# Attention passes written out with constant waits; routing in three pieces and closing in two halves in the expert stage

## The chip, the cores and the metric

The kernel runs on one core of a Trainium2 chip. The metric is the device time of one execution in microseconds, lower is better; the time before is the median of three runs. The five engines of the core have instruction streams of their own and meet only at semaphores: TensorE (PE in the profile; its weight loads are PEld), VectorE (DVE), ScalarE (ACT), GpSimd (POOL) and SyncE (SP), which here issues all transfers.

## The reference

One transformer layer on an input of shape (2, 1024, 256), in float32:

```
x = layernorm(x + attention(x)); x = layernorm(x + ffn(x))
attention: 16 query heads, 4 key/value heads, head size 128
  y     = causal softmax(rope(q) rope(k)^T / sqrt(128)) v
  o_gla = gated linear attention: S = S * exp(logsigmoid(k)/16) + softmax(k) v^T,  o = softmax(q) S
  out   = (0.5 y + 0.5 o_gla) Wo
ffn: 8 experts of width 176, the two largest of softmax(x gate_w^T) weighted by their probabilities,
  y = sum_e comb_e * (silu(x w1_e^T) * (x w2_e^T)) w3_e^T, plus a shared expert of width 352
```

## The kernel before, in words

The kernel is two blocks of hand-ordered code, attention and experts. In both, every engine walks one common list of steps and issues its own part of each step; semaphores count what each engine has finished, and a wait names a semaphore and the count to reach. The order is written out by hand; there is no planner.

**Attention** (lines 249 to 900). The work is cut into units: one query head times four row tiles of 128 (two units per head and batch). Scores of a row go to one of two score banks in PSUM; VectorE adds the mask and takes the row maximum in one custom instruction (L799), ScalarE takes the exponential (L697), GpSimd normalises the row (L873), TensorE transposes the probabilities into a ring of three banks (L571) and adds the gated part on the diagonal (L577), VectorE or ScalarE moves the turned bank to SBUF, and TensorE multiplies it with the values (L586). Steps that prepare the next head or the next key/value head (projections, rotary terms, the gate, transposes at L468 and their split into a high and a low half) are woven in between; `SLOTS` and `START` hold this order. A body of 16 units handles two key/value heads (g = 0 and 1). It is run for two batches and two pairs of heads, that is four times. `walk` (L325) issues the start, then a loop over b and p, then a loop of one turn for the first pair of the last batch, then a tail written out with the steps that still have a use.

Within the loop a wait's count depends on b and p: `Tally.at` (L54) adds a register base that `enter_body` sets. Those waits are computed on the engine that waits. The first three ring steps of a body don't know who used the banks last, so they wait until all moves so far are done (L487, L488); later ones wait for the bank's own last user. SyncE has its own loops for the loads (L445 to L450). A semaphore `scores_seen` is raised ahead of every row maximum (L797), which gives the wait on the scores an instruction of its own.

**Experts** (lines 958 to 1348). The routed experts' rows and the shared expert's are laid side by side as 14 tiles of 128 hidden rows; tiles 0 to 2 are the shared expert's. The 2048 tokens are four blocks of 512. For a block and a tile, UP makes two products (a_bank, b_bank; 12 matmuls) and, for routed tiles, one matmul spreads the token's weight over the tile (c_bank, L1088); ScalarE takes silu of a_bank (L1188), VectorE multiplies (L1311, L1318), ScalarE and GpSimd split the product into high and low halves (L1192, L1343), and DOWN, two tiles later, adds 12 matmuls into y_bank. All numbers are split into a high and a low half; the weight lots are split during block 0 (UPW, DOWNW: high half by ScalarE, low half by VectorE for the first lots and by GpSimd for the others, L1336).

`expert_plan` is the common list. Its dictionary `beside` puts other steps between the tiles of block 0: the normalisation and transposes of blocks 1 to 3 (LN, X1), their gate logits (LOGITS: TensorE makes them, ScalarE copies them, BACK: TensorE transposes them back, VectorE copies), and the routing (ROUTE: maximum, exponential on ScalarE, sum, the two largest and their places, and the weights; once for block 0 and once for blocks 1 to 3 together). The two c_banks are handed on in the order of the list: each user waits until the user two places before has been read.

After each block the closing adds the residual, takes mean and deviation and normalises: FINISH for blocks 0 to 2, LAST for block 3. The block of VectorE begins with a wait on two small transfers (L1200), gate weights and the row of expert numbers (iota).

## Time and profile before

| | |
|---|---|
| median of three runs | 1410.62 us (1409.36 to 1411.41) |
| the profiled execution's own time | 1407.82 us |
| its span, first to last instruction | 1406.0 us |
| mean granted clock of TensorE | 0.98 |
| busy: TensorE, its weight loads | 1326.1 us (94%), 1100.0 us (78%) |
| busy: VectorE, ScalarE, GpSimd | 840.0, 793.5, 760.9 us (60%, 56%, 54%) |
| attention block | 0 to 1115 us |
| expert block | 1115 to 1406 us |

The span is shorter than the execution's time by what lies around the first and the last instruction. Busy time is a sum over stages with different limits, so the stretches have to be looked at one by one. The clock column is the share of full speed that TensorE was granted; 1.00 is 2.4 GHz and 0.50 is 1.2 GHz. Matmuls are pipelined: their ends are modelled, and a matmul may start before the modelled end of the one ahead of it.

### The profile page before, as it was taken

How to read it: one execution, taken by the hardware profiler on the slowest of the kernel's cores; microseconds unless marked ns; L12 is line 12 of the kernel's file. 1: busy time of each engine (PE TensorE's matmuls, PEld its weight loads, DVE VectorE, ACT ScalarE, POOL GpSimd, SP SyncE). 2: the span in 40 equal slices, each digit the busy share in tenths (PEclk: the TensorE clock that was granted, in tenths of full speed). 3: DMA queues.
4: the chain of work that ended last, by engine and by line, in shares of the span. 5: the costliest groups of instructions: out<-in, count | busy, mean ns of one | idle time of the engine just before them, and what ended most of it. 6: DMA issues, size and time to landing. Idle time of an engine off the chain costs nothing. (4 is left out here: it accounts for less than half of the span.)

```text
span 1406.0 us, 24349 instructions
## 1 busy us (share of the span) xinstructions
PE 1326.1 (94%) x8020; PEld 1100.0 (78%) x8020; DVE 840.0 (60%) x1871; ACT 793.5 (56%) x1964; POOL 760.9 (54%) x532
## 2 busy tenths in 40 slices
PE   6599999999999999999999999999999689999997
PEld 5478878877887788788878887887878467788886
DVE  2767676665757665857676767667675445333233
ACT  4477657565756575657566755766556244423232
POOL 0566556655756565756565656765665134524242
PEclk9799999999999999999999999999999899999999
DMA  6000001000000100000001000000002100000000
GB/s 183 0 17 16 9 3 44 16 9 8 12 16 9 38 24 1 9 16 16 8 2 46 16 8 1 9 1 9 1 9 106 55 1 1 16 1 16 1 16 15
DMA packets 22958, 27.53 MB, mean 20 GB/s; under 512 B 3488, under 2 KB 20128, under 8 KB 22448
## 3 DMA queue, kind: packets, MB, share of 16 engines
q1 hardware_dynamic: 22832, 25.93, 5.9%
q8 instruction: 69, 1.13, 0.4%
q14 instruction: 57, 0.47, 0.1%
HBM read 23.83 MB, written 2.10 MB: 18 GB/s over the span
## 5 line engine op out<-in xcount | busy, mean ns | idle before, releaser
L873 POOL TENSOR_TENSOR probs<-probs,row_rec 128x128 f32<-128x128 f32 (+7 forms) x256 | 328.5, 1294 | 257.0 <-DVE row_rec L804 256.9
L586 PE MATMUL o_bank<-pt,v 128*128 128x512 f32 (+3 forms) x768 | 290.3, 490 | 0.0
L697 ACT ACTIVATE probs<-s_bank,row_negmax 128x128 f32<-128x128 f32 (+7 forms) x256 | 189.5, 740 | 110.4 <-DVE row_negmax L799 109.9
L799 DVE CUSTOM_DVE_ANT_0 s_bank<-s_bank,causal 128x128 f32<-128x128 f32 (+7 forms) x256 | 194.5, 762 | 66.8 <-PE s_bank L558 63.9
L571 PE MATMUL ring<-ident,probs 128*128 128x128 f32 x1152 | 182.9, 276 | 5.8 <-DVE pt L809 4.5
L571 PEld LDWEIGHTS ring<-ident,probs 128*128 128x128 f32 x1152 | 142.9, 143 | 56.8 <-issue 35.5
L558 PE MATMUL s_bank<-k_th,q_th 128*128 128x512 f32 (+3 forms) x384 | 162.9, 424 | 3.8 <-ACT probs L697 2.2
L586 PEld LDWEIGHTS o_bank<-pt,v 128*128 128x128 f32 x768 | 129.2, 190 | 40.1 <-issue 26.9
L809 DVE TENSOR_TENSOR pt<-ring,tri 128x512 f32<-128x512 f32 (+3 forms) x256 | 117.5, 482 | 46.8 <-PE ring L577 45.8
L558 PE MATMUL s_bank<-k_tl,q_th 128*128 128x512 f32 (+3 forms) x384 | 134.8, 351 | 0.0
L558 PE MATMUL s_bank<-k_th,q_tl 128*128 128x512 f32 (+3 forms) x384 | 134.6, 351 | 0.0
L878 POOL TENSOR_TENSOR o_l<-o_raw,o_h 128x512 fp32r<-128x512 f32 x64 | 98.4, 1538 | 57.3 <-ACT o_h L713 56.2
L867 POOL TENSOR_TENSOR rope_sin<-q_room,sin_t 128x512 f32<-128x512 f32 x64 | 97.3, 1542 | 58.9 <-ACT pt L637 47.5
L1311 DVE TENSOR_TENSOR silu<-b_bank,silu 128x512 f32<-128x512 f32 x56 | 38.7, 691 | 143.8 <-PE b_bank L1082 129.9
L1343 POOL TENSOR_TENSOR hid_l<-hid,hid_h 128x512 fp32r<-128x512 f32 x44 | 56.6, 1287 | 125.0 <-ACT hid_h L1192 125.0
L637 ACT ACTIVATE pt<-ring 128x512 f32<-128x512 f32 x128 | 76.2, 595 | 76.6 <-PE ring L571 76.2
L633 ACT ACTIVATE q_soft<-q_room,q_negmax 128x128 f32<-128x128 f32 x256 | 99.9, 395 | 18.8 <-DVE q_rot L837 17.7
L577 PE MATMUL ring<-qg_t,kg_t 128*128 128x128 f32 x512 | 99.7, 279 | 0.0
L558 PEld LDWEIGHTS s_bank<-k_th,q_th 128*128 128x128 f32 x384 | 74.1, 193 | 23.5 <-issue 7.4
L1192 ACT ACTIVATE hid_h<-hid 128x512 fp32r<-128x512 f32 x44 | 27.9, 635 | 108.1 <-PE y_bank L1098 89.9
L558 PEld LDWEIGHTS s_bank<-k_tl,q_th 128*128 128x128 f32 x384 | 74.2, 193 | 14.8 <-issue 7.4
L606 PE MATMUL ring<-wo_h,o_h 128*128 128x256 f32 x256 | 81.9, 320 | 2.7 <-issue 2.7
(186 smaller groups left out, 3305.9 us busy)
## 6 DMA issues: line engine op xcount, KB each, us to landing
k_room<-_attn_hidden_states_dram SPq DMA_DIRECT2D x8, 512.0 KB, 4.5
wq_raw<-in_L_attn_Wq_dram SPq DMA_DIRECT2D x8, 512.0 KB, 3.8
wo_raw<-in_L_attn_Wo_dram SPq DMA_DIRECT2D x16, 256.0 KB, 2.7
xs<-_attn_hidden_states_dram SPq DMA_DIRECT2D x1, 2048.0 KB, 10.8
out_dram<-z SPq DMA_DIRECT2D x4, 512.0 KB, 2.9
q_room<-in_up_dram SPq DMA_DIRECT2D x1, 1792.0 KB, 7.0
k_room<-in_up_dram SPq DMA_DIRECT2D x1, 1792.0 KB, 11.6
down_raw<-in_down_dram SPq DMA_DIRECT2D x1, 1792.0 KB, 7.0
```

The costliest lines, as they stand in the source:

```text
L558: last = pe.matmul(dst[:, a:a + w], qs[h % 2][:, tile], ks[:, a:a + w], start=(k == 0), stop=(k == 2), skip_group_check=True)
L571: last = pe.matmul(dst[:, t * P:(t + 1) * P], probs[i][:, j * P:(j + 1) * P], ident[:, :], is_transpose=True, start=(t == first), stop=Tru ...
L577: last = pe.matmul(dst[:, first * P:(first + 1) * P], kg_t[g][:, j * P:(j + 1) * P], qg_t[h % 2][:, j * P:(j + 1) * P], start=False, stop= ...
L586: pe.matmul(o_bank[:, a:], v_sb[g][:, j, :], pt[:, n % RING, a:], start=(n == 0), stop=False, skip_group_check=True).then_inc(sems["pv"], 1)
L606: last = pe.matmul(bank[:, i * C:(i + 1) * C], o[:, h, (2 * r + i) * P:(2 * r + i + 1) * P], w[:, h, :], start=(k == 0), stop=(k == len(pa ...
L633: last = act.activation(dst[:, j, :], src[:, j, :], ACT.Exp, bias=neg_max[:, j:j + 1], accum_out=total[:, j:j + 1])
L697: act.activation(probs[i][:, :], s_bank[t % 2][:, 0:(i + 1) * P], ACT.Exp, scale=-1.0, bias=neg_max[:, i:i + 1], accum_out=row_sum[:, i:i ...
L799: dve.tensor_tensor_reduce(scores, scores, causal[:, T - (i + 1) * P:], -1.0, 3e38, ALU.add, ALU.min, neg_max[:, i:i + 1]).then_inc(sems[" ...
L809: dve.tensor_tensor(pt[:, n % RING, a:], bank[:, a:], tri[:, 0:QW - a], ALU.mult).then_inc(sems["ring_dve"], 1)
L867: pool.tensor_tensor(a[:, :, s], c[:, :, 1 - s], sin_t[:, :, :], ALU.mult).then_inc(sems[signal], 1)
L873: pool.tensor_tensor(probs[i][:, :], probs[i][:, :], row_rec[:, i:i + 1].to_broadcast([P, (i + 1) * P]), ALU.mult).then_inc(sems["norm"], 1)
L878: pool.tensor_tensor(o_l[part], o_raw[:, u, :], o_h[part].bitcast(F32), ALU.subtract).then_inc(sems["split_pool"], 1)
```

## The change

Attention: the loops of `walk` and of SyncE's loads are written out in Python, so that each of the four passes is code of its own and every wait names a constant. The tallies run through from the start and are not set anew, the ring's history and the other notes are kept from pass to pass, and `scores_seen` is gone.

Experts: BACK of blocks 1 to 3 moves to the slot after that of its LOGITS. ROUTE becomes three steps (maximum and subtraction; sum to the largest values; places and weights); for block 0 they follow one another, for blocks 1 to 3 they stand behind tiles 9, 10 and 11. VectorE's wait on the small transfers moves from the head of its block to the routing. The up weights' two transfers get a semaphore each. LAST is done in two halves of two row tiles, the first released after half of the last DOWN, each with a transfer of its own, and a square root of a constant is computed ahead of it.

The diff, cut to its core:

```diff
 class Tally:
-    def __init__(self, start, body):
-        self.start, self.body = start, body
+    def __init__(self):
         self.base, self.n = 1, 0
     def at(self, more=0):
-        return self.base + (self.n + more)
-    def enter_body(self, b, p):
-        self.base, self.n = b * (PAIRS * self.body) + p * self.body + (1 + self.start), 0
+        return self.base + self.n + more
...
             follow(start, 0, None)
-            with eng.Fori(0, B - 1) as b, eng.Fori(0, PAIRS) as p:
-                follow_body(b, p)
-            with eng.Fori(0, PAIRS - 1) as p:
-                follow_body(B - 1, p)
-            follow_body(B - 1, PAIRS - 1, tail)
+            for b in range(B):
+                for p in range(PAIRS):
+                    follow(tail if (b, p) == (B - 1, PAIRS - 1) else body, b, p)
...
                     if len(history) >= BANKS:
                         wait_at(*history[-BANKS])
-                    else:
-                        wait_at("ring_act", 0)
-                        wait_at("ring_dve", 0)
...
                     dve.wait_ge(sems["scores"], tally["row_max"].at(1))
-                    dve.sem_inc(scores_seen, 1)
...
-    beside = {3: [("DOWNW", 1), ("X1", 1), ("LN", 2), ("UPW", 5)], 4: [("LOGITS", 1), ("BACK", 1), ("UPW", 6)], 5: [("DOWNW", 2), ("X1", 2), ("UPW", 7)],
-              6: [("LOGITS", 2), ("BACK", 2), ("LN", 3), ("UPW", 8)], 7: [("DOWNW", 3), ("X1", 3), ("UPW", 9)],
-              8: [("LOGITS", 3), ("BACK", 3), ("UPW", 10)], 9: [("DOWNW", 4), ("ROUTE", 1), ("UPW", 11)], 10: [("UPW", 12)],
-              11: [("DOWNW", 5), ("UPW", 13)], 12: [("DOWNW", 6)]}
+    beside = {3: [("DOWNW", 1), ("X1", 1), ("LN", 2), ("UPW", 5)], 4: [("LOGITS", 1), ("UPW", 6)], 5: [("BACK", 1), ("DOWNW", 2), ("X1", 2), ("UPW", 7)],
+              6: [("LOGITS", 2), ("LN", 3), ("UPW", 8)], 7: [("BACK", 2), ("DOWNW", 3), ("X1", 3), ("UPW", 9)],
+              8: [("LOGITS", 3), ("UPW", 10)], 9: [("BACK", 3), ("DOWNW", 4), ("ROUTE", 1, 0), ("UPW", 11)], 10: [("ROUTE", 1, 1), ("UPW", 12)],
+              11: [("DOWNW", 5), ("ROUTE", 1, 2), ("UPW", 13)], 12: [("DOWNW", 6)]}
...
-                eng.wait_ge(in_up, 16 if step[1] < HALF_UP else 32)
+                eng.wait_ge(in_up[step[1] // HALF_UP], 16)
...
+                    if (i, k, j) == (NBLK - 1, MT - 1, 1):
+                        last.then_inc(S["half_down"], 1)
...
             dve.memset(eps[:, :], EPS).then_inc(S["eps_set"], 1)
-            dve.wait_ge(in_small, 32)
...
+                if name == "LAST":
+                    act.activation(warm[:, :], eps[:, 0:1], ACT.Sqrt).then_inc(S["warmed"], 1)
+                    for part in range(2):
+                        act.wait_ge(S["stat2"], reached[step]["stat2"] - 2 + 2 * part)
+                        act.activation(std[:, 2 * part:2 * part + 2], mv[:, 2 * part:2 * part + 2, 1], ACT.Sqrt, bias=eps[:, 0:1]).then_inc(S["dev2"], 1)
...
+                dve.wait_ge(S["half_down"], 1)
+                add_and_measure(0)
+                scale(0)
+                upto(dve, "down", ("DOWN", NBLK - 1, MT - 1))
+                add_and_measure(1)
+                scale(1)
...
                 if name == "ROUTE":
+                    dve.wait_ge(in_small, 32)
                     route(step)
```

`add_and_measure` adds the residual for two row tiles, takes their statistics and aggregates; `scale` waits for ScalarE's square root, takes the reciprocal and normalises the two tiles. SyncE sends each half when its two tiles are done.

## Rows read from the trace of the kernel before

**Rows 1.** The head of the page: span and instruction count.

```profile
span 1406.0 us, 24349 instructions
```

**Rows 2.** Windows: from:to, length, busy us of PE, PEld, DVE, ACT, POOL; PEclk, DMA.

```profile
76.25:347.46 271.21, 264.86 (x1637) 218.42 (x1637) 180.79 (x397) 172.07 (x455) 165.44 (x113) 0.99 0.05 15
347.46:614.75 267.29, 262.71 (x1638) 217.10 (x1637) 178.97 (x397) 170.91 (x449) 164.42 (x112) 0.99 0.05 15
614.75:879.87 265.12, 260.94 (x1637) 215.78 (x1638) 180.13 (x397) 170.96 (x449) 164.22 (x113) 1.00 0.05 15
...
1128.10:1207.40 79.30, 69.93 (x385) 55.52 (x384) 39.01 (x124) 37.77 (x64) 36.92 (x29) 1.00 0.00 1
```

**Rows 3.** Sequencer instructions by line: ns least/median/most, first and last start.

```profile
L346 PEldq COMPARE_BRANCH  x3: 67/83/3428, 339.1 to 609.8; - x3
...
L480 PEldq ALU_OP  x374: 32/32/42, 73.2 to 608.1; - x187
...
L797 DVEq EVENT_SEMAPHORE  x256: 21/21/1556, 54.2 to 1086.9; - x128
```

**Rows 4.** Timeline of TensorE around the jump: start us, length us, [idle before].

```profile
340.40 0.28 PE L606 MATMUL ring<-wo_l,o_h 128*128 128x256 f32 x1
340.51 0.28 PE L606 MATMUL ring<-wo_h,o_l 128*128 128x256 f32 x1
342.67 0.54 PE L558 MATMUL s_bank<-k_th,q_th 128*128 128x512 f32 x1 [1.88 <-ACT probs L697]
```

**Rows 5.** Windows of two stretches at half clock.

```profile
343.00:346.40 3.40, 3.40 (x12) 2.80 (x11) 1.04 (x2) 0.00 (x0) 1.97 (x2) 0.50 0.03 10
...
1114.40:1128.10 13.70, 5.48 (x16) 4.39 (x17) 6.49 (x31) 5.79 (x9) 2.16 (x2) 0.50 0.42 143
```

**Rows 6.** Waits of TensorE: us in total, times, longest us.

```profile
PE ring L468 <- DVE k_tl L741: 7.7, 7, 1.1
...
PE ring L571 <- DVE pt L809: 4.5, 8, 1.1
...
PE a_bank L1082 <- POOL up_l L1336: 3.4, 1, 3.4
...
PE c_bank L1126 <- ACT k_room L1170: 2.0, 2, 1.4
...
PE c_bank L1126 <- ACT q_room L1170: 1.4, 2, 0.7
...
PE y_bank L1098 <- POOL down_l L1336: 0.4, 1, 0.4
```

**Rows 7.** Timeline at the entry into the expert block.

```profile
1115.45 1.28 ACT L1142 ACT_TABLE_LOAD   x1 [8.80 <-PEq L253]
1115.53 0.06 DVE L1199 MEMSET eps<- 128x1 f32 x1 [0.36 <-PEq L253]
...
1117.57 1.17 DVE L1274 BATCH_NORM_AGGREGATE mv_all<-stats 128x2 f32<-128x6 f32 x16 [1.98 <-DMA iota<-in_iota_dram]
```

**Rows 8.** Timelines of VectorE, ScalarE and GpSimd around the routing of blocks 1 to 3.

```profile
1188.77 0.92 DVE L1232 MAX8 best<-prob 128x8 f32<-128x8 f32 x12
...
1193.36 0.68 DVE L1311 TENSOR_TENSOR silu<-b_bank,silu 128x512 f32<-128x512 f32 x1
...
1189.72 0.60 ACT L1188 ACTIVATE silu<-a_bank 128x512 f32<-128x512 f32 x1
...
1196.74 1.26 POOL L1336 TENSOR_TENSOR up_l<-k_room,up_h 128x512 fp32r<-128x512 f32 x1
```

**Rows 9.** Timeline of VectorE in the closing of the last block.

```profile
1397.63 1.22 DVE L1258 TENSOR_TENSOR z<-y_bank,xs 128x1024 f32<-128x1024 f32 x1 [4.11 <-PE y_bank L1098]
...
1401.08 0.18 DVE L1268 RECIPROCAL rstd<-std 128x4 f32<-128x4 f32 x1 [0.37 <-ACT std L1195]
```

**Rows 10.** Transfers: count, KB each, median us from issue to landing.

```profile
wo_raw<-in_L_attn_Wo_dram SPq DMA_DIRECT2D x16, 256.0 KB, 2.7
...
out_dram<-z SPq DMA_DIRECT2D x4, 512.0 KB, 2.9
```

More of the change, by code:

```diff
@@ L323, in quarters, with walk @@
             return bank[:, :].rearrange("p (i d) -> p i d", d=D)
-        def walk(eng, kind, handle, begin=lambda: None):
-            tally = {k: Tally(n_start.get(k, 0), n_body[k]) for k in n_body}
+        def walk(eng, kind, handle):
+            tally = {k: Tally() for k in n_body}
             def follow(plan, b, p):
-                begin()
                 for step in plan:
@@ L443, in loads @@
                         load_x(next_batch)
-            with sp.Fori(0, B - 1) as b:
-                with sp.Fori(0, PAIRS - 1) as p:
-                    loads(b, p, b, p * 2 + 2)
-                loads(b, PAIRS - 1, b + 1, 0)
-            with sp.Fori(0, PAIRS - 1) as p:
-                loads(B - 1, p, B - 1, p * 2 + 2)
+            for b in range(B):
+                for p in range(PAIRS):
+                    if p < PAIRS - 1:
+                        loads(b, p, b, p * 2 + 2)
+                    elif b < B - 1:
+                        loads(b, p, b + 1, 0)
             for g, kv, pair in ((0, KV - 2, 1), (0, KV - 1, 0), (1, KV - 1, 1)):
@@ L1065, in _ @@
                 sp.dma_start(out[i * QW:(i + 1) * QW, :].rearrange("(j p) c -> p j c", p=P), z[:, :, :]).then_inc(out_done, 16)
[L1066 to L1068 removed]
+            for part in range(2):
+                rows, tiles = slice((NBLK - 1) * QW + part * 2 * P, (NBLK - 1) * QW + (part + 1) * 2 * P), slice(2 * part, 2 * part + 2)
+                sp.wait_ge(S["last_ln"], 2 * part + 2)
+                sp.dma_start(out[rows, :].rearrange("(j p) c -> p j c", p=P), z[:, tiles, :]).then_inc(out_done, 16)
+            sp.wait_ge(out_done, 16 * (NBLK + 1))
         @block.tensor
@@ L1217, in rows @@
                     return t[:, part, :]
-                experts_row = iota[:, :].unsqueeze(1).to_broadcast([P, n, E])
-                upto(dve, "logits", ("BACK", 0 if step[1] == 0 else NBLK - 1))
-                dve.tensor_reduce(top[:, part], rows(logits), AX.X, ALU.max).then_inc(r, 1)
-                held(1)
-                dve.tensor_tensor(rows(prob), rows(logits), wide(top), ALU.subtract).then_inc(r, 1)
-                upto(dve, "expo", step)
-                dve.tensor_reduce(total[:, part], rows(prob), AX.X, ALU.add).then_inc(r, 1)
-                held(3)
-                dve.reciprocal(inv[:, part], total[:, part]).then_inc(r, 1)
-                held(4)
-                dve.tensor_tensor(rows(prob), rows(prob), wide(inv), ALU.mult).then_inc(r, 1)
-                held(5)
-                for j in range(part.start, part.stop):
-                    last = dve.max(best[:, j, :], prob[:, j, :])
-                last.then_inc(r, 1)
+                if step[2] == 0:
+                    upto(dve, "logits", ("BACK", 0 if step[1] == 0 else NBLK - 1))
+                    dve.tensor_reduce(top[:, part], rows(logits), AX.X, ALU.max).then_inc(r, 1)
+                    held(1)
+                    dve.tensor_tensor(rows(prob), rows(logits), wide(top), ALU.subtract).then_inc(r, 1)
+                    return
+                if step[2] == 1:
+                    upto(dve, "expo", ("ROUTE", step[1], 0))
+                    dve.tensor_reduce(total[:, part], rows(prob), AX.X, ALU.add).then_inc(r, 1)
+                    held(3)
+                    dve.reciprocal(inv[:, part], total[:, part]).then_inc(r, 1)
+                    held(4)
+                    dve.tensor_tensor(rows(prob), rows(prob), wide(inv), ALU.mult).then_inc(r, 1)
+                    held(5)
+                    for j in range(part.start, part.stop):
+                        last = dve.max(best[:, j, :], prob[:, j, :])
+                    last.then_inc(r, 1)
+                    return
+                experts_row = iota[:, :].unsqueeze(1).to_broadcast([P, n, E])
                 held(6)
@@ L1387, in layer @@
         q_room, k_room = (ctx.enter_context(nc.sbuf_tensor(n, [P, NT * GD], F32)) for n in ("q_room", "k_room"))
-        in_up = ctx.enter_context(nc.semaphore("in_up"))
+        in_up = [ctx.enter_context(nc.semaphore(f"in_up{n}")) for n in range(2)]
         up_raw = [room[:, 0:HALF_UP * 2 * C].rearrange("p (k w c r) -> p k w c r", w=2, c=CT, r=P) for room in (q_room, k_room)]
```

92 lines of the change are left out of this document (52 added, 40 removed).

## The prediction

> **What bounds the kernel now.** The profiled execution took 1407.82 us, 1406.0 of it span [rows 1]; the three timed runs have their median at 1410.62 us, 2.8 above it. All durations below are of the profiled execution; the gain is worked out there and taken off the median at the end.
>
> I read the stages first. In each pass of the attention body TensorE is busy all but 4 to 6 us of some 265, so attention is bound by TensorE, and an edit there pays only where TensorE stands or runs at its lower clock. In the first tiles of the expert stage, 1128 to 1207 us, it is idle for 9.4 of 79.3 us [rows 2]. Three stretches can therefore give something back: odd places in attention, the entry into the expert stage, and its first tiles. VectorE, ScalarE and GpSimd are busy for less than three quarters of these stretches and matter only as the last wait ahead of a matmul.
>
> The best evidence on the loop is in the first three rows of [rows 2]. They are the same 1636 matmuls in the same order, cut at the same matmul. The first two passes ran with loop registers, 271.21 and 267.29 us. The third is behind a loop of a single turn, so its waits are on constants already (register additions are found from 73 to 608 us only, in the first two passes [rows 3]), and it took 265.12 us. So this trace shows what the unrolled body does: 6.1 and 2.2 us, 8.3 in all, are what the first two passes lose against it, and the question is which part of that belongs to the loop.
>
> **The change part by part, attention.** One backward jump is taken in the whole run, at 339 us: TensorE's branch instruction lasted 3428 ns, against 67 to 83 ns for the others, which fall through [rows 3]. The matmuls queued ahead of it hide the first part. The last of them starts at 340.51 and the next at 342.67: 2.16 us where 0.12 is usual, so 2.04 us are lost [rows 4]. Right behind it 3.4 us run at half the clock with TensorE busy throughout: at full speed that work takes 1.7 us, so 1.7 more are lost [rows 5]. Jump and slow stretch together: 3.7 us, and both go when there is no jump. What is late next there? Nothing: the entry from the third pass into the fourth has no jump taken, and the third pass in [rows 2] reaches across it at full clock. Bounds: 2.0 if the clock falls there anyway, 3.7 if not.
>
> Three stretches like it stand in the first two passes; the first row of [rows 5] is one, and the other two begin at 312.2 and 448.8 us and cost 1.7 us each. These two follow the wait of the query transposes on VectorE's low halves, which comes seven times at 1.1 us [rows 6], and only two of the seven are followed by a slow stretch. The edit does not touch that wait. I count these two at nothing and keep plus or minus two of them for the range.
>
> What is left of the 8.3 is 8.3 - 3.7 - 3.4 = 1.2 us, for the register instructions and the start of the first pass, where the pipeline is still filling. Register instructions run ahead of the engines; I take 0.3 and keep 0 and 1.2.
>
> The counter on scores goes: 256 semaphore instructions of 21 ns on VectorE, each holding a wait [rows 3]. TensorE feels VectorE there only in the eight waits of the probability turns, 4.5 us in all [rows 6]. If the wait moves into the masking instruction itself, each is shorter by about a tenth of a microsecond; if it stays an instruction of its own, nothing changes. I take 0.3, bounds 0 and 0.8. Exact waits for the first three banks of a pass, SyncE's unrolled loads, and the two semaphores of the up weights cost and give nothing: the third pass waits coarsely too and loses nothing visible, and the weights landed before the expert stage starts. Attention: 3.7 + 0.3 + 0.3 = 4.3 us.
>
> **Entry into the expert stage.** VectorE's wait on two small transfers moves from the head of its block to the routing. Today its aggregates begin at 1117.57, ended by the transfer of iota, while its memset was over at 1115.59 [rows 7]. They can begin at about 1115.65: 1.9 us. The aggregates take 1.17, so they end at 1116.8, and the square root's table is in at 1116.73 [rows 7]: no new wait takes its place. ScalarE still waits for the same transfers, but only at the gate weights, several microseconds later. TensorE runs at half clock here until 1128 [rows 5]; starting earlier, its first tile may fall more or less into the slow stretch, plus or minus 1.5. I take 1.9, bounds 0.5 and 3.4.
>
> **Logits moved apart.** TensorE transposes the logits back right behind the matmuls that make them, and waits for ScalarE's copy: four waits, 3.4 us in all [rows 6]. Three of them get a tile of matmuls in between (the first keeps its place); these are 3.4 - 0.7 = 2.7 us. In an unbroken run each matmul starts 0.16 before the modelled end of the last (340.40 + 0.28 against 340.51 in [rows 4]), so each idle stretch is worth 0.16 more: 2.7 + 0.5 = 3.2. In exchange the second half of the next block's transposes needs the bank of that transpose, so VectorE's small copy, with the first half's four transposes as cover: I put 0.1 on each of two, bounds 0 and 0.7 (the wait it resembles most). Net 3.0.
>
> **Routing in three pieces.** For blocks 1 to 3 the routing today sits on VectorE in one piece between tiles 9 and 10. ScalarE has the activation of tile 10 done at 1189.72 + 0.60 = 1190.32, but VectorE takes it up only at 1193.36, 3.04 us late; the chain behind it (product, high half, low half, low weights of tile 12) ends at 1198.00, and TensorE stands for 3.4 us [rows 6, 8]. Afterwards the first piece comes before tile 10, the second (sum to maxima, 1.8 us) behind its product, the third (1189.69 to 1193.36, 3.7 us) behind that of tile 11. Tile 10 goes ahead 3.0 us earlier, and the chain with it. TensorE itself arrives some 0.3 earlier, because the 0.4 wait for the low down-weights shrinks too. So 3.4 becomes about 0.7, and with 0.2 of the other wait the part gives 2.9. The third piece pushes the product of tile 12 back by 0.7; the down matmuls lag two tiles, which covers it, and without that cover it costs 0.7. GpSimd's and ScalarE's order is the same, two table loads included. Bounds 1.0 (GpSimd's 1.3 us subtractions are the next limit and eat most of it) and 3.6.
>
> **Closing in halves.** The first half starts after 6 of the 12 last matmuls, 0.7 us earlier (0.12 each). But VectorE works through both halves in sequence: one more round trip for the deviation (0.37 idle and 0.18 for the reciprocal [rows 9]), two additions of half size for one of 1.22, some 0.2 more, and 0.1 for the extra waits: 0.85. The last transfer is half as big. By the rows 512 KB take 2.9 us and 256 KB 2.7 us, the latter a load [rows 10], so 0.2 comes back. Sum 0.7 - 0.85 + 0.2, about 0; bounds a loss of 0.6 and a gain of 0.7. The square root's table is loaded in time as it is, so the warming instruction gives nothing.
>
> The Trainium skill ("DMA: Bandwidth & Descriptors", section Anatomy of one DMA) has about 2.0 us of a transfer fixed and the rest at 436 GB/s; by that, as an estimate, halving saves 0.6 of 3.2 us, and the closing would gain 0.4 where the rows say nothing. The row for 512 KB, 2.9 us, is 0.3 under that rule; no run here shows a store of 256 KB yet.
>
> Sum: 4.3 + 1.9 + 3.0 + 2.9 + 0 = 12.1 us. The profiled execution would take 1395.7, the median 1410.6 - 12.1 = 1398.5 us.
>
> **The rivals.** (a) The expert stage is held by the next engine: GpSimd's subtractions and the two table loads keep tile 12 late, and the moved transposes wait for their copies. Then routing gives 1.0 and logits 2.0: 9.2 us in all, 1401.4. For it: the chain ends on GpSimd [rows 8]; against it: GpSimd idles before that chain. (b) The jump's cost was hidden or comes back as clock loss elsewhere: 12.1 less 3.7, 1402.2; with two more slow stretches at the query waits, 3.4 on top, 1405.6. For it: slow stretches occur without jumps too; against it: the third pass. (c) More is gained: the two slow stretches and the start loss go as well, 1398.5 - 3.4 - 1.2 = 1393.9. (d) Slower: straight code four times as long has to be fetched, and if TensorE finds the next instructions missing, each miss costs what the jump did, 3.7 us. From four misses on (12.1/3.7 = 3.3) the change loses; with one in each half pass, eight, it is 1398.5 + 29.6 = 1428.1. For it: the jump's 3428 ns show the price of code that is not at hand; against it: the third and fourth passes run straight through, with nothing of the kind.
>
> **How the numbers follow.** Forecast 66%, (a) 12%, (b) 10%, (c) 8%, (d) 4%. The forecast's own spread is plus or minus 3 (one slow stretch of 1.7, and the bounds above); with (a), (c) and the nearer half of (b) the range is 1393.5 to 1403.5. A measurement of this kernel tells about 0.2%, 2.8 us, from no change: faster by more needs a gain over 2.8 us, which the forecast, (a), (b) and (c) all have, so 94%; 3% for no change, 3% for slower, mostly (d).
>
> **What would show it.** No taken branch and no slow stretch near the second pass's start; first and second pass within 2 us of 265 unless a slow stretch falls into them; aggregates of the expert stage 0.1 us behind the memset; one wait for the logits' copy instead of four; the wait for tile 12's low weights under 1 us; the closing as long as now. Wrong it would be if the passes keep 267 us or more without half clock, if a wait for the copies or for GpSimd stands where the old ones stood, or if TensorE shows unexplained gaps in straight code.

## The result, and where the 20 us came from

The changed kernel takes 1389.52 us (median, 1388.68 to 1389.78) against 1409.99 us of the kernel before (1406.69 to 1411.41). The ratio is 0.9857, 95% interval [0.9839, 0.9875]: 20.5 us faster, where 12.1 were forecast, and 4 us below the low end of the range. The direction was right and the size was not. The profiled execution took 1388.68 us; its span is 19.3 us shorter than the one before. One execution of e3 ran far slower than all others, 2185 us, and is left out of its median and ratio.

Line numbers below are those of the changed kernel's file or of the experiment's own, so L468 of before is L456 here, and L1082 is L1064. The head of its page:

```profile
span 1386.7 us, 22413 instructions
```

Its windows (columns as in [rows 2]): the three attention passes cut at the same matmul as before, the whole of attention behind the start, and the first expert tiles from tile 2 to the second block.

```profile
78.22:343.70 265.48, 261.41 (x1636) 215.70 (x1637) 182.40 (x397) 171.52 (x455) 163.50 (x113) 1.00 0.05 15
343.70:608.03 264.33, 260.74 (x1637) 215.73 (x1637) 180.93 (x397) 170.35 (x449) 163.73 (x113) 1.00 0.05 15
608.03:872.42 264.39, 260.80 (x1637) 215.77 (x1638) 180.93 (x397) 170.31 (x449) 163.70 (x113) 1.00 0.05 15
71.90:1106.00 1034.10, 1012.32 (x6341) 835.24 (x6339) 699.26 (x1543) 652.26 (x1714) 633.74 (x435) 1.00 0.05 16
1123.09:1189.86 66.77, 64.08 (x359) 52.58 (x357) 38.30 (x113) 33.42 (x58) 34.36 (x27) 0.97 0.00 1
```

The passes of 271.21, 267.29 and 265.12 us in [rows 2] are now 265.48, 264.33 and 264.39. The granted clock stands at 1.00 from 71.9 to 1106 us, so none of the slow stretches of before is left there. The same tiles of the expert stage took 72.70 us before (1134.51 to 1207.21).

At the place of the old jump ([rows 4]), TensorE's timeline no longer shows a break: 0.12 us from the last output projection to the scores, where it was 2.16.

```profile
340.10 0.28 PE L591 MATMUL ring<-wo_h,o_l 128*128 128x256 f32 x1
340.22 0.39 PE L543 MATMUL s_bank<-k_th,q_th 128*128 128x512 f32 x1
```

TensorE's waits (us in total, times, longest), to be held against [rows 6]. The first two rows are of the whole run, the others of the expert stage:

```profile
PE ring L456 <- DVE k_tl L720: 8.0, 7, 1.1
PE ring L556 <- DVE pt L787: 3.6, 9, 1.1
...
PE y_bank L1080 <- POOL hid_l L1364: 1.1, 1, 1.1
PE c_bank L1110 <- ACT q_room L1154: 0.7, 1, 0.7
PE a_bank L1064 <- POOL up_l L1357: 0.5, 1, 0.5
```

The wait for tile 12's low weights fell from 3.4 to 0.5 us, and of four waits for the logits' copy one is left. At the entry, against [rows 7], the aggregates start with the memset instead of 2 us behind it:

```profile
1106.35 1.28 ACT L1126 ACT_TABLE_LOAD   x1 [7.57 <-PEq L247]
1106.41 0.06 DVE L1188 MEMSET eps<- 128x1 f32 x1 [0.34 <-PEq L247]
1106.41 1.17 DVE L1296 BATCH_NORM_AGGREGATE mv_all<-stats 128x2 f32<-128x6 f32 x16
```

Cut at the same instructions in both traces, the span's 19.3 us are:

| stretch | before | after | gained | forecast |
|---|---|---|---|---|
| start, up to the first cut of the passes | 76.25 | 78.22 | -2.0 | 0 |
| attention, to the last output projection | 1035.9 | 1024.8 | 11.1 | 4.3 |
| entry, to the first transposes of x | 8.9 | 6.9 | 2.0 | 1.9 |
| those transposes to tile 2 | 13.4 | 13.1 | 0.3 | 0 |
| tiles 2 to 13 of block 0 (routing, logits) | 72.7 | 66.8 | 5.9 | 5.9 |
| the rest, to the last matmul | 190.0 | 188.6 | 1.4 | 0 |
| last matmul to the end (closing) | 8.8 | 8.3 | 0.5 | 0 |

So the miss lies in attention, and smaller pieces of it in the steady tiles and at both ends. In other profiles of this study the first row varies from 75.6 to 78.9 us, of kernels with the same start. e1, with the same attention as the changed kernel, has the 75.6, so the 2.0 us are no cost that the change shows.

### The profile page after: what moved, and what is told of

Its sections match the earlier page's. It is cut to its first block and busy times, and to the rows that moved or that the text cites. A ratio compares the mean times of both kernels' runs of the same rounds, so it can differ in the third digit from the quotient of the medians.

```text
span 1386.7 us, 22413 instructions
## 1 busy us (share of the span) xinstructions
PE 1318.5 (95%) x8020; PEld 1094.6 (79%) x8020; DVE 847.4 (61%) x1873; ACT 791.0 (57%) x1966; POOL 758.8 (55%) x532
```

## The experiments

Theories. A slow stretch is one of 3.4 us at half clock; a turn of the key head is the passage from one key head to the next, of which each kernel has seven. **T1**: at the turn, waits computed in registers make TensorE's idle time a little longer, and this lets its clock fall; constants shorten it. **T2**: the slow stretches come by chance, whatever the idle time. **T3**: the steady tiles gain by the place of buffers. **T4**: the counter on scores costs more than the forecast gave it.

### e1, e2: each half of the change alone

```
e1:  attention() of the changed kernel + experts() of before
e2:  attention() of before + experts() of the changed kernel
```

> The attention half of the change alone (written out, constant waits, no counter on scores); the expert stage is that of the kernel before. Theory 1 (the register waits themselves lengthen TensorE's idle at the turn from one key head to the next, and the two later slow-clock stretches of 1.7 us follow from that, so both go): 8 to 10 us faster than before, about 1401, no half clock between 75 and 1106 us in the profile, and runs that lie closer together than those of before. The sum on record (4.3 us for attention; the two later slow stretches are chance and stay): about 1405.7, with half-clock stretches still to be found behind the query transposes. If the straight code itself costs something at the start (the first transfer of the changed kernel starts 0.9 us later and the start is 2.2 us longer), this kernel shows it too.

> The expert half of the change alone (routing in three pieces, logits moved apart, wait on the small transfers moved, closing in halves); attention still loops. The sum on record: 1.9 + 3.0 + 2.9 + 0 = 7.8 us faster, about 1402.2. By the trace of the changed kernel: 2.0 at the entry, some 6.5 in the first tiles, 1.8 in the steady tiles, 0.5 in the closing, 10.8 us together, about 1399.2. The passes stay at 271, 267 and 265 us within two slow stretches, and the runs stay as far apart as those of before.

Measured: e1 1402.52 us, ratio 0.9949 [0.9934, 0.9964], 7.2 us faster; e2 1398.12 us, 0.9916 [0.9903, 0.9930], 11.5 us faster. e1's granted clock stays at 1.00 from 75.6 to 1103.6 us, and its passes take 265.40, 264.44 and 264.38 us, as in the whole change. But its first expert tiles lose something that before did not. The windows of e1 (tiles 2 to 13; then a stretch within them):

```profile
1123.17:1198.30 75.13, 66.41 (x359) 53.59 (x357) 36.10 (x112) 33.34 (x58) 35.63 (x28) 0.95 0.00 1
1185.52:1192.34 6.82, 5.60 (x13) 4.49 (x14) 1.02 (x3) 2.27 (x4) 4.92 (x4) 0.50 0.00 0
```

Behind the old 3.4 us wait for tile 12 the clock now falls to half for 6.8 us, and the tiles take 75.13 us instead of 72.70. Attention gave 11.1 us here too, and 2.4 of them were lost in the next stage. Behind the same wait the clock falls in e4, e5 and e6 as well, but not in before and e3, so this loss comes and goes. The two halves make 18.7 of the 20.5 us, so neither hides the other. e2's tiles take 66.87 us, as in the whole change; its slow stretches at 313.8, 344.4 and 450.2 us answer to those of before at 312.3, 343.0 and 448.8.

### e4: the counter on scores

```
     (attention of the changed kernel, cut to the place)
     dve.wait_ge(sems["scores"], ...)
+    dve.sem_inc(scores_seen, 1)
```

> As e1 (attention written out with constants, expert stage of before), but the counter on scores stays: VectorE again has a semaphore instruction of its own behind each wait for scores. Theory (from the eight turns to probabilities, whose gap on TensorE went from 0.70 to 0.55 us): 1.2 us slower than e1. The sum on record: 0.3 us slower, bounds 0 and 0.8. Rival: the gap shrank through the constants, then there is no difference to e1 and the gap stands at 0.55 here too.

Measured: 1403.18 us, 0.9956 [0.9942, 0.9970], 0.7 us slower than e1. The medians can't settle 1.2 against 0.3; the passes can. e4's windows, then e1's for its second pass:

```profile
341.36:606.20 264.84, 260.81 (x1637) 215.77 (x1637) 180.77 (x397) 170.29 (x449) 163.82 (x113) 1.00 0.05 15
606.20:870.99 264.79, 260.76 (x1636) 215.74 (x1636) 180.78 (x397) 170.42 (x449) 163.79 (x113) 1.00 0.05 15
```

```profile
340.98:605.42 264.44, 260.86 (x1636) 215.78 (x1637) 180.99 (x397) 170.31 (x449) 163.73 (x113) 1.00 0.05 15
```

Each of the first three passes is 0.4 us longer with the counter. The fourth takes 232.5 us in e4 and 230.6 in e1, but e4's ends at half clock and e1's doesn't; other profiles without the counter that end so take 232.1, which is 0.4 again. That makes 1.6 us in four passes. The forecast had 0.3, bounds 0 and 0.8. T4 holds.

### e5, e6: which engine's loop costs what

```
e5:  only TensorE written out;   e6:  VectorE, ScalarE, GpSimd written out, TensorE loops
+    if kind in (...):
+        for b, p in ((0, 0), (0, 1), (1, 0)):
+            follow_body(b, p)
     else: (the loops)
```

> The kernel before, in which only TensorE's order of the eight heads is written out (its waits still computed from the same counts, now as constants); VectorE, ScalarE, GpSimd and SyncE keep their loops and registers. What the sum on record says of the jump (TensorE's own branch costs 2.0 us and the slow stretch behind it 1.7): 3.4 us faster, about 1406.3, no gap of 2.2 us between the first and the second pass. Rival: VectorE's and ScalarE's branches, which last 2.2 to 2.9 us at the same point, take its place, and TensorE waits there for most of 2 us all the same. At the turn from one key head to the next, theory 1a (VectorE's register waits are late) leaves the two gaps at 0.98 and 1.35 us and slow stretches behind some of them; theory 1b (TensorE's own register waits) brings them to 0.72 and 1.42 and the slow stretches are gone.

> The counterpart of e5: VectorE, ScalarE and GpSimd are written out with constants, TensorE and SyncE keep loops and registers. TensorE's jump keeps its 2.0 us. Theory 1a (VectorE's register waits): the two gaps at the turn of the key head are 0.72 and 1.42 us as in the constant passes, no slow stretch behind them; some 2 x 1.7 + 4 x 0.2 = 4 us faster, about 1405.5. Theory 1b (TensorE's registers): gaps of 0.98 and 1.35 as before, slow stretches behind some of them, no faster than before. Theory 2 (slow stretches are chance): gaps of 0.72 and 1.42, and slow stretches nevertheless.

Measured: e5 1408.48 us, 0.9982 [0.9968, 0.9997]; e6 1406.90 us, 0.9984 [0.9971, 0.9997]. By these ratios e5 gains 2.5 us and e6 2.3, less than the 3.4 and 4 put on record. In both profiles the end of attention runs at half clock for longer than in before, which costs 0.9 us. TensorE's timeline around the jump in e5, and VectorE's there:

```profile
344.43 0.39 PE L581 MATMUL ring<-qg_t,kg_t 128*128 128x128 f32 x2
347.31 0.48 PE L575 MATMUL ring<-ident,probs 128*128 128x128 f32 x1 [2.50 <-DVE pt L813]
```

```profile
345.15 0.16 DVE L808 RECIPROCAL row_rec<-row_sum 128x1 f32<-128x1 f32 x1 [2.44 <-issue]
```

TensorE's timeline around the jump in e6:

```profile
338.95 0.28 PE L610 MATMUL ring<-wo_h,o_l 128*128 128x256 f32 x1
341.53 0.50 PE L562 MATMUL s_bank<-k_th,q_th 128*128 128x512 f32 x1 [2.31 <-issue]
```

In e5 TensorE doesn't jump, and stands 2.50 us nevertheless, 3 us after the place of its old jump: VectorE stood 2.44 us for its own jump (2.16 in before, hidden below TensorE's). In e6, where VectorE has no jump, the same two reciprocals follow one another without a break, and TensorE's own jump is back. The rival on record for e5 came true: one engine's jump takes the place of the other's, and only both together are worth the stall. The turn of the key head is read in the next group.

### e7, e17, e18: does a longer gap bring the slow clock back?

```
+    if (h, u, n) == (3, 0, 0):
+        dve.memset(late[:, :], 0.0)      (256, 512 or 768 columns)
     pt_free(dve, tally, step, b, p)
```

> The changed kernel, in which VectorE clears a scratch tile of 256 columns (about 0.3 us) ahead of the masking that releases the bank for the first query transposes at each turn of the key head, so that TensorE's first gap there grows from 0.64 to about 0.95 us, nearly as long as in the register passes of before; everything is constants still. Theory 1 (the longer idle is what lets the clock fall): slow stretches of 1.7 us come back behind some of the seven turns; 7 x 0.3 = 2.1 us for the gaps and 1.7 for each stretch, some 2 to 3 of them as before (5 of 12 register turns in three profiles had one), together 4 to 7 us slower than the changed kernel, 1394 to 1397, with runs that lie further apart. Theory 2 (registers or chance, not the length of the gap): 2.1 us slower, about 1391.6, full clock throughout attention.

> As e7, but VectorE clears 512 columns, so that the first gap at the turn of the key head is about 1.1 us instead of 0.86 (0.64 in the changed kernel), both gaps together about 2.5. Theory 1 (length of the idle time lets the clock fall): at least as many slow stretches as the register passes of before, 3 or more of 7 turns; 7 x 0.5 + 3 or more x 1.7 = 8.5 us or more slower than the changed kernel, 1398 or more. Theory 2 (chance, or something else in the register passes): 0 or 1 stretches, 3.5 to 5 us slower, 1393 to 1394.5.

> As e17 with 768 columns: the first gap about 1.35 us, both together about 2.75. Theory 1: slow stretches behind more of the turns than in e17, 4 or more of 7; 7 x 0.75 + 4 x 1.7 = 12 us or more slower than the changed kernel, 1401.5 or more. Theory 2: 0 or 1 stretches, 5 to 7 us slower, 1395 to 1396.5.

Measured: e7 1392.90 us, e17 1395.85 us, e18 1399.54 us (ratios to before 0.9881 [0.9858, 0.9904], 0.9895 [0.9872, 0.9918], 0.9936 [0.9917, 0.9954]): 3.4, 6.3 and 10.0 us above the changed kernel. In e18's profile three of the seven turns are followed by a slow stretch; the first of them, then TensorE's timeline at one turn in before, in the changed kernel and in e18:

```profile
444.20:447.60 3.40, 2.98 (x8) 1.84 (x9) 2.25 (x4) 1.69 (x3) 2.30 (x2) 0.50 0.00 0
```

```profile
308.26 0.71 PE L468 MATMUL ring<-ident,k_room 128*128 128x128 f32 x5
309.69 0.65 PE L468 MATMUL ring<-ident,q_rot 128*128 128x128 f32 x4 [0.72 <-DVE pt L809]
311.42 0.66 PE L468 MATMUL ring<-ident,q_rot 128*128 128x128 f32 x4 [1.07 <-DVE k_tl L741]
```

```profile
309.46 1.03 PE L456 MATMUL ring<-ident,k_room 128*128 128x128 f32 x8
310.86 0.66 PE L456 MATMUL ring<-ident,q_rot 128*128 128x128 f32 x4 [0.37 <-DVE pt L787]
312.67 0.66 PE L456 MATMUL ring<-ident,q_rot 128*128 128x128 f32 x4 [1.15 <-DVE k_tl L720]
```

```profile
440.67 1.03 PE L457 MATMUL ring<-ident,k_room 128*128 128x128 f32 x8
442.82 0.66 PE L457 MATMUL ring<-ident,q_rot 128*128 128x128 f32 x4 [1.12 <-DVE pt L790]
444.62 0.69 PE L457 MATMUL ring<-ident,q_rot 128*128 128x128 f32 x2 [1.15 <-DVE k_tl L721]
```

Two short stands follow each other, and the edit does touch the first: 0.72 us of idle time with registers, 0.37 with constants. Over all seven turns, in before and in the changed kernel:

```profile
PE ring L468 <- DVE pt L809: 4.2, 7, 0.7
```

```profile
PE ring L456 <- DVE pt L787: 2.6, 7, 0.4
```

With the gaps counted from start to start of the matmuls (about 0.27 more each), over the profiles of before, the changed kernel and e1 to e18:

| the two gaps together | where | turns followed by a slow stretch |
|---|---|---|
| 2.06 us | changed kernel and others without the counter | 0 of 77 |
| 2.14 us | constants with the counter, and e6's register passes | 0 of 26 |
| 2.28 us | e7 | 1 of 7 |
| 2.33 us | register passes of before, e2, e3, e5 | 7 of 16 |
| 2.55 us | e17 | 2 of 7 |
| 2.81 us | e18 | 3 of 7 |

None of 103 turns with the short gaps was hit, and 13 of 37 with the longer ones. Registers on TensorE don't do it by themselves: e6's four register turns, with 2.14 us, were not hit, and e7, e17 and e18 are constants throughout. So T2 falls. The times agree: in e18 seven gaps of 0.75 us and three stretches of 1.7 us make 10.4 us, and 10.0 were measured; for e17 it is 3.4 + 3.4 against 6.3. e17 and e18 each brought one stretch less than T1 put on record, and one and two more than T2 allowed. T1's direction holds; its numbers were too high. Why one turn is hit and another with the same gaps isn't stays open. e5 and e6 tell who is late: with VectorE, ScalarE and GpSimd in registers the first gap is 0.91 us, with TensorE alone in registers 0.79 (and 0.07 comes off the second), with none 0.72, and 0.64 without the counter.

The Trainium skill ("TensorE: Matmul & The Clock Gate", section What's actually happening) says that the moment at which the clock changes isn't tied to the kernel's own start and so varies from run to run. The rows agree only in part. In e18 all seven gaps are equal and the third, fourth and fifth turns were hit, in e7 the sixth, in e17 the third and the seventh. But of the four register turns the third was hit in all of before, e2, e3 and e5, the second in three of them, the first and the fourth in none, so the profiles aren't independent draws.

### e9, e10, e11: the terms of the expert stage

```
e9:   9: [("BACK", 3), ("DOWNW", 4), ("ROUTE", 1, 0), ("ROUTE", 1, 1), ("ROUTE", 1, 2), ("UPW", 11)], 10: [("UPW", 12)]
e10:  4: [("LOGITS", 1), ("BACK", 1), ("UPW", 6)]   (likewise 6 and 8)
e11:  one addition, deviation and transfer behind the last matmul, as in before
```

> The changed kernel with the routing of blocks 1 to 3 in one piece again, between tiles 9 and 10; everything else as changed. The sum on record gave the three pieces 2.9 us (bounds 1.0 and 3.6): 1392.4, with the wait for tile 12's low weights back at 3.4 us instead of 0.5. Rival (the clock goes with it): e1 and e4, which keep the old expert stage, show 6.8 us at half clock behind that very wait, so some 3 us more are lost and it takes 1395 or more. Second rival: GpSimd holds the tile anyway, then 1390 to 1391.

> The changed kernel with the logits of blocks 1 to 3 turned back right behind the matmuls that make them, as before; everything else as changed. The sum on record gave the move 3.0 us: 1392.5, with three waits of about 0.8 us for ScalarE's copy back in the trace. Rival: with the routing in pieces the first tiles wait for the other engines anyway and part of it is hidden, 1390 to 1391.

> The changed kernel with the closing in one piece again: one addition, one deviation, one transfer of 512 KB behind the last matmul; the warming instruction ahead of it stays. The sum on record gave the halves nothing (bounds a loss of 0.6 and a gain of 0.7): the same time, 1389.5, the last transfer 2.7 to 2.9 us. By the two traces the halves gain 0.5: the last transfer takes 2.15 us for 256 KB instead of 2.91 for 512 KB and the last issue comes 0.3 later behind the last matmul, so 1390.0 here. Below half a microsecond the times can't tell; the stretch from the last matmul to the end of the span decides.

Measured: e9 1395.58 us, 0.9907 [0.9891, 0.9923], 6.1 above the changed kernel; e10 1393.22 us, 0.9891 [0.9875, 0.9907], 3.7 above; e11 1388.91 us, 0.9862 [0.9844, 0.9881], no difference. The wait for tile 12 in e9, and the windows of its tiles 2 to 13 and of a stretch within them:

```profile
PE a_bank L1064 <- POOL up_l L1357: 4.8, 1, 4.8
```

```profile
1124.91:1196.93 72.02, 64.71 (x359) 52.85 (x357) 38.01 (x113) 33.53 (x58) 35.63 (x28) 0.95 0.00 1
1183.40:1190.20 6.80, 4.02 (x10) 3.15 (x11) 1.38 (x2) 3.44 (x7) 5.93 (x5) 0.50 0.00 0
```

The same tiles in e10, and the waits for the logits' copy there:

```profile
1122.20:1192.48 70.28, 64.49 (x358) 52.26 (x357) 37.25 (x112) 33.33 (x58) 34.35 (x27) 0.98 0.00 1
```

```profile
PE c_bank L1110 <- ACT k_room L1154: 2.0, 2, 1.3
PE c_bank L1110 <- ACT q_room L1154: 0.7, 1, 0.7
```

The four corners are 72.7 us (neither), 72.0 (logits moved alone, e9), 70.3 (pieces alone, e10) and 66.8 (both). The logits alone bring 0.7 us net, not the 3.0 of the forecast. Up to tile 11 they do bring 3.5; then TensorE waits 4.8 instead of 3.4 us for tile 12, which takes 1.3 back, and the clock falls behind that wait, which takes 1.6. The rival with the clock holds for e9. The pieces alone bring 2.4 (forecast 2.9), and would bring 3.1 without a slow stretch at tile 3, which costs e10 0.7. The changed kernel's profile has the same one, and so do those of e2 and e15, while e7, e8, e11, e13, e14, e17 and e18, with the same order of tiles, have none and take 66.0 to 66.4 us. So both together bring 5.9 with it and 6.3 to 6.7 without.

e11's stretch from the last matmul to the end is 8.76 us against 8.26: the halves gain 0.5 us, below what the times can tell. Other profiles bear it out: 8.2 to 8.3 us with these halves, 8.7 to 8.8 without, but for e1 with 9.6.

### e3, e8, e13, e14, e15: the place of the buffers

```
e3:   eps, pad = sb("eps", [P, 1]), sb("pad", [P, 1])             (in the kernel before)
e13:  the changed kernel, warm declared behind z
e14:  the changed kernel, the hidden tiles 64 bytes further on
e8:   padding, all that TensorE reads on multiples of 512 bytes;   e15:  e8, the hidden tiles 64 bytes on
```

> The kernel before with one unused tensor of 4 bytes a partition behind eps, so that the expert stage's buffers lie 4 bytes further on, as they do in the changed kernel by its new tensor for the warming instruction; no instruction differs. Theory 3 (the 4 bytes are what makes the steady expert tiles 1.8 us shorter): the 1076 matmuls of the steady stretch take 187.2 us instead of 189.0 and the kernel is about 1.8 us faster, 1408.2. Rival (it is the order of the first tiles, or where the code lies): 189.0 as before, no change of the time. The sum on record had nothing on this.

> The changed kernel with unused tensors as padding, so that every buffer that TensorE reads starts at a multiple of 512 bytes of its partition; no instruction differs. e3 showed that moving the hidden tiles by one place of 32 bytes (from 32 off a multiple of 64 to a multiple) took the spacing of the down matmuls from 117 to 113 ns. Theory 3 (matmuls run faster from operands on a 64-byte boundary, and in the changed kernel x, the keys, the values, the transposed probabilities and the output projection's operands are still 32 bytes off one): up matmuls of 512 columns go from 235 to some 222 ns, those of 256 columns of the output projection from 117 to 120 down to 113, in all 10 to 20 us faster, about 1370 to 1380. Rival (only the hidden tiles, or only weights that are loaded anew for each matmul, matter): the same time as the changed kernel within 1 us.

> The changed kernel with the tensor of the warming instruction declared last, so that the hidden tiles lie where they lay before (352 bytes off a multiple of 512); no instruction differs. If the place alone does it: down matmuls 117 ns apart again, the steady stretch of 1076 matmuls 189.0 instead of 187.2 us, 1.8 us slower than the changed kernel, 1391.3. If the place matters only together with something else of the old kernel: 113 ns and 1389.5.

> The changed kernel with the hidden tiles 64 bytes further on (448 off a multiple of 512 instead of 384; the down weights stay at 64). If only the place of the hidden tiles to a multiple of 64 counts: 113 ns as in the changed kernel. If it is their place relative to the down weights in steps of 128 (the same offset in both gave 120 ns in e8): 120 ns. Anything else leaves the rule open.

> As e8 (everything TensorE reads on multiples of 512 bytes), but the hidden tiles 64 bytes on. Relative place: 113 ns for the down matmuls instead of the 120 of e8, and the up matmuls stay at 227 to 231; then this layout has the best of both and the steady stretch takes about 183 us. Place by itself: 120 ns as in e8.

Buffers are laid out in steps of 32 bytes, so the new tensor of 4 bytes moves those behind it by 32 (the expectation of e3 says 4). Measured: e3 1406.86 us, 0.9987 [0.9975, 1.0000]; e8 1390.57 us, 0.9863 [0.9839, 0.9886]; e13 1390.24 us, 0.9875 [0.9859, 0.9892]; e14 and e15 one execution each, 1390.35 and 1385.64 us. The same steady stretch in before, the changed kernel, e3, e13, e8 and e15, in this order:

```profile
1205.57:1394.55 188.98, 188.98 (x1077) 164.32 (x1076) 62.83 (x107) 62.41 (x98) 66.21 (x50) 1.00 0.03 9
```

```profile
1188.27:1375.44 187.17, 187.17 (x1077) 162.23 (x1075) 62.80 (x107) 63.02 (x100) 68.14 (x50) 1.00 0.03 9
```

```profile
1204.51:1391.70 187.19, 187.19 (x1076) 162.24 (x1075) 62.83 (x107) 62.06 (x98) 66.34 (x50) 1.00 0.03 9
```

```profile
1187.44:1376.42 188.98, 188.98 (x1077) 164.31 (x1076) 62.80 (x107) 63.21 (x100) 68.06 (x50) 1.00 0.03 9
```

```profile
1191.62:1378.78 187.16, 187.16 (x1076) 164.90 (x1075) 62.81 (x107) 63.12 (x100) 67.95 (x50) 1.00 0.03 9
```

```profile
1186.21:1372.43 186.22, 186.22 (x1076) 164.11 (x1075) 62.79 (x107) 63.31 (x100) 68.19 (x50) 1.00 0.03 9
```

No instruction of the stretch differs, TensorE is never idle in it, and the 32 bytes are worth 1.8 us of it both ways: e3 gains them in the kernel before, e13 loses them in the changed one. That is T3. (e13's time is only 0.7 us above the changed kernel's; in its profile the slow stretch at tile 3, worth 0.7, is missing.) As a rule of alignment T3 fell: e8 was to take 1370 to 1380 us. The down matmuls are 117 ns apart (before, e13), 113 (after, e3), 119 (e14), 120 (e8, all on multiples of 512) and 118 (e15), while e8 and e15 bring the up matmuls from 231 to 236 down to 227 to 233. Less time between up matmuls and more between down matmuls cancel in e8. By what rule the places decide stays open, and also which tile's place counts: the products that feed the hidden tiles moved with them, and the up matmuls became 0.3 us longer in all although nothing that they read had moved.

### e12, e16: a version faster than both

```
+    for _ in range(22): pe.matmul(s_bank[0][:, 0:P], ident, ident, is_transpose=True, ...)   (end of attention)
+    for _ in range(26): pe.matmul(y_bank[:, 0, 0:P], ident, ident, is_transpose=True, ...)   (start of the expert stage; 12 more at two waits)
     last tile: the eight hid_h matmuls ahead of the wait for hid_l
     closing: add_and_measure(0), add_and_measure(1), scale(0), scale(1)
e16: and x moved to the up weights' offset (64 bytes) to a multiple of 512
```

> A try at something faster than the changed kernel, by what its trace shows. (1) Transposes of the identity that nobody reads fill TensorE's idle time at the entry of the expert stage (about 6.7 us ahead of the first tile, 1.5 and 2.2 us behind), so that it doesn't fall to half clock from 1106 to 1116 and at 1130; work at half clock there is about 6 us, so up to 3 us and 1.4 us. (2) In the last tile the eight down matmuls that need only the high half of the hidden tile run ahead of the wait for the low half: 1.0 us. (3) VectorE adds and measures the second half before it scales the first: 0.6 us. If all hold, 5 to 6 us faster than the changed kernel, about 1384; if the idle transposes don't hold the clock or delay the first real ones, 1.6 us, about 1388.

> The kernel of e12 with x's two halves moved so that they have the same offset to a multiple of 512 bytes as the up weights (64), the hidden tiles staying where they are; no instruction differs from e12. In e8 the up matmuls were 227 to 231 ns apart with both at 0, against 231 to 236 in the changed kernel: if the relative place does it, 672 up matmuls x 4 to 5 ns = 3 us faster than e12, about 1382.5; if x's own place on a multiple of 64 is enough, the same; if it needs multiples of 128 or more, nothing, 1385.7.

Measured: e12 1385.68 us, 0.9841 [0.9826, 0.9857]; e16 1382.02 us (1380.58 to 1382.36), 0.9814 [0.9800, 0.9829], 7.5 us below the changed kernel. The first expert tiles with their entry in the changed kernel and in e12, then e16's steady stretch:

```profile
1107.00:1185.00 78.00, 70.17 (x371) 56.30 (x371) 43.13 (x135) 41.20 (x69) 35.74 (x29) 0.92 0.07 26
```

```profile
1106.80:1185.00 78.20, 74.93 (x429) 60.64 (x426) 44.59 (x131) 41.27 (x69) 35.69 (x28) 1.00 0.06 24
```

```profile
1184.61:1369.65 185.04, 185.04 (x1076) 162.58 (x1075) 62.80 (x107) 63.25 (x100) 68.12 (x50) 1.00 0.03 9
```

The idle transposes hold the clock at 1.00 through the entry (0.92 in the changed kernel), which gives 2.0 us up to tile 2 and 0.7 behind it, less than the 4.4 hoped for. The 0.7 are the slow stretch at tile 3, which other profiles lack without the transposes. From the last output projection to the second block e12 and e16 take 84.1 and 83.3 us, the ten other profiles with this order 85.9 to 87.4, so a gain of some 2 to 3 us is shown. The last tile gives 1.0 and the closing 0.5. The profiled execution of e12 is its fastest, 1382.36 us; the other four took 1385.6 to 1386.9, and where they lose 3 us isn't traced. e16's five lie within 1.8 us. Moving x takes 2.2 us off the steady stretch, with the up matmuls of the second bank 227 ns apart; so x at the offset of the up weights is enough and multiples of 512 aren't needed; whether it is the common offset or x's own place on a multiple of 64 isn't told apart.

## Why the forecast was off, by its own steps

- **The jump, 3.7.** Right in place and, for this profile, in size: the stall of 2.04 and the slow stretch behind it are gone. The 1.7 of the slow stretch are not in every execution: e3 has a jump of the same kind with full clock behind it. The jump was read from TensorE alone; e5 shows that TensorE's edit by itself would only have uncovered VectorE's jump.
- **"The edit does not touch that wait. I count these two at nothing".** This step failed. The wait on VectorE's low halves is as long as before, 1.1 us; but the gap just ahead of it is shorter with constants, 0.37 instead of 0.72 us, and the slow stretches followed the two gaps together. Worth 3.4 us for the two stretches of this profile (7 of 16 register turns were hit, 1.75 of four on average) and 4 x 0.2 for the gaps. The rows for it were there: both stretches stand in register passes, none in the constant ones. The rival (c) named this, with 8%, and its 1393.9 us are still 4.4 above the measured time, for the terms below.
- **The counter, 0.3.** Mis-sized: 1.6 us (e4). The forecast looked for it in the waits at the probability turns alone. From e4 to the changed kernel these went from 4.8 to 3.6 us in all, and the first waits at the turns of the key head from 3.1 to 2.6.
- **The tail of attention.** Not in the sum: 24 matmuls of its last output projection ran partly at half clock before (4.1 us from first to last start, 2.8 after), 1.3 us. That is luck of the profiled execution and no gain of the edit: of the fifteen profiles with attention written out (the changed kernel, e1, e4, e7 to e18) eleven end at half clock with 4.2 to 4.3 us, and e2, with the attention of before, doesn't. The 11.1 of attention are then 3.7 + 3.4 + 0.8 + 1.6 + 1.3, and 0.3 that aren't traced.
- **Entry, 1.9.** Right: 2.0, the aggregates without any wait behind the memset.
- **Logits 3.0 and routing 2.9.** The sum met the 5.9 of the trace, in part by luck: without the slow stretch from 1130 to 1133.4, behind the 2.2 us wait for the low down-weights, it would have been 6.6. Each term was near its size where nothing took it back, 3.5 and 3.1. But they were priced as if independent, and they aren't: e9 leaves only 0.7 of the logits' 3.5, as the wait at tile 12 grows and the clock falls behind it. The pieces are what lets the logits' gain count.
- **Closing, 0.** 0.5 us gained, within the bounds. The two halves of VectorE's chain cost 1.0, as worked out (0.85), and the start is 0.7 earlier, as said; the term that failed is the transfer.

VectorE in the changed kernel's closing, and the transfers by size (count, KB each, median us to landing), against [rows 9, 10]:

```profile
1378.12 0.69 DVE L1267 TENSOR_TENSOR z<-y_bank,xs 128x512 f32<-128x512 f32 x1 [3.61 <-PE y_bank L1080]
...
1383.21 0.17 DVE L1280 RECIPROCAL rstd<-std 128x2 f32<-128x2 f32 x1 [0.36 <-ACT std L1184]
```

```profile
out_dram<-z SPq DMA_DIRECT2D x3, 512.0 KB, 2.9
...
out_dram<-z SPq DMA_DIRECT2D x2, 256.0 KB, 2.1
```

The row of a 256 KB load, 2.7 us, was the wrong neighbour for a store. The rule of the Trainium skill ("DMA: Bandwidth & Descriptors", section Anatomy of one DMA), by which the forecast's estimate had 0.6 less for half the bytes, is nearer to the measured 0.8. It is fitted there to transfers that GpSimd issues, while SyncE issues these, and both stores are faster than it says: 2.9 and 2.1 us against 3.2 and 2.6.

- **The steady tiles, 0.** Not in the sum. The forecast gave the warming instruction nothing and overlooked that it brings a tensor of 4 bytes, whose 32 bytes of place gave 1.8 us; the last wait for the hidden tile took 0.3 back.
- **Slower by missed fetches (d).** Nothing of it: at the place of the old jump the matmuls follow 0.12 us apart, and the passes take 264.3 to 265.5 us.

## What to carry to other kernels

When a loop is written out, compare passes that already run on constants with those that don't, and take the whole difference seriously, down to tenths of a microsecond in gaps ahead of a known wait: where the clock's fall hangs on them, two or three tenths can cost 1.7 us, at some turns and not at others. A slow stretch in one profile is a chance and not a fixed price, so look at several profiles before crediting an edit with its end. Waits that one engine has in a row aren't independent terms: price them together, or much of the gain of the first is paid back at the second. And any new tensor moves its neighbours, so look at the spacing of unchanged instructions before crediting an edit with a gain.

## What the runs showed that was not expected

- Two stands of TensorE in a row, none above 1.42 us from start to start, were followed by 3.4 us at half clock in 13 of 37 turns when together they came to 2.28 to 2.81 us, in none of 103 when they came to 2.06 or 2.14.
- A taken jump stops VectorE for 2.2 to 2.4 us, about as long as TensorE (2.0 to 2.5), and in e5 nothing hid it.
- The same fp32 matmuls of 256 columns are 113 to 120 ns apart in kernels that differ only in where buffers lie, those of 512 columns 227 to 236.
- Transposes that nobody reads, put into the idle time of the entry, raised the granted clock there from 0.92 to 1.00.
